# Four filler matmuls on TensorE around the turn of delta times u, in an eight-core kernel of state-space scan, experts and attention

## The chip, the cores and the metric

One Trainium2 chip (trn2), all eight NeuronCores, cores 0 to 3 on one die and 4 to 7 on the other. All cores start the same program on their own tokens and exchange nothing; the time is that of the slowest core, in device microseconds. "PE" is TensorE, "ACT" ScalarE, "DVE" VectorE, "POOL" GpSimd, "SP" SyncE.

## The reference

Input x has 4 sequences of 256 tokens and 256 features. Four residual steps follow one another; the change touches the first:

```python
x = x + tanh(g_xattn[0]) * ssm(ctx_1024, layernorm(x), ...)      # Mamba-like scan, 16 states
x = x + tanh(g_ffn[0])   * moe0(layernorm(x), ...)               # 8 experts, top 2, and a shared one
x = x + tanh(g_xattn[1]) * attention(layernorm(x), ctx_1024, ...)# 32 heads, rotary positions
x = x + tanh(g_ffn[1])   * moe1(layernorm(x), ...)               # 8 experts, top 2

# inside ssm, b sequences, e = 256 channels, n = 16 states
u = silu(conv(in_proj(h)));  B, C, dt_lo = split(x_proj_w @ u)
delta = softplus(dt_proj_w @ dt_lo + dt_proj_b)
state = state * exp(delta_t * A) + (delta_t * u_t) * B_t          # for each token t
y_t = sum_n state * C_t
```

## The kernel before

Each core computes 128 tokens, half a sequence. A core with a second half also needs the state with which its half begins. It does not scan the first half for it: the state after 128 tokens is a sum over those tokens of `exp(A * sum of later deltas) * delta * u * B`, and this sum is made with matmuls. The other half, the core's own, is scanned on DVE, two states a group.

There is no scheduler. Each engine runs the list of instructions that its own function writes, in that order, and waits on semaphores (`wait_ge`) by name. The stretch that matters here stands in `_(pe)`:

- `exponents(e, blocks)` (L1118 when recorded) makes the arguments of the exponentials, from `sums`, the running sums of delta, one half `e` of the channels at a time, four blocks of 32 tokens each. Each of its matmuls uses 32 rows of the array and writes 512 columns. The ACT function `factors(i)` (L588) takes the exponential of each block, into `factor_ready`. The banks in which the arguments stand are used twice, so `exponents(1, range(0, 2))` waits for `factor_ready` 2 and `exponents(1, range(2, 4))` for 3.
- `spread(...)` (L1123) copies four rows of B or C onto all partitions, four matmuls of 128 columns in bf16. ACT copies the result of three of them out (`widen_b`, L604), which counts `b_copied`.
- the turn of delta times u (L1147): two transposes of `du_pre` (made by POOL, L457) into `DU_T`. DVE waits for it in `step_products` (L806), eight products, one per block.
- `state_rows(e)` (L1133) makes the sum itself once four products are there (`step_ready`). ACT copies its result (L620) and one more `widen_b`, then goes on with `decays` (L599), the exponentials of the scan, behind which DVE scans.
- `keep_warm(n, spare)` (L1052): `n` filler matmuls of 128 rows, 128 columns and 512 moving columns in bf16, from a tile of zeros into a bank that nobody reads at that time. The kernel before has 43 of them, most in front of waits.

All matmuls here but fillers and spreads are of float32, and each of those shows as two instructions in the profile.

Of the kernel before, what the change touches and what calls it, by code (L numbers as in the profile page):

```python
# [95 lines left out]
def program(nc, first, dt_w, x_batch, mixer_w, x_own, consts, consts_bf, kv, wq, wout, bout, gu0, down0, gu1, down1,  # L96
            out):
    ctx = ExitStack()
    with ctx:
# [6 lines left out]
        bank = [ctx.enter_context(nc.psum_tensor(f"bank{i}", [P, 512], F32)) for i in range(8)]  # L106
# [941 lines left out]
        def _(pe):  # L1048
            def keep_warm(n, spare):

                for _ in range(n):
                    pe.matmul(spare[:, 0:FILL], warm[:, 0:P], warm[:, 0:FILL], start=True, stop=True)  # L1052
# [60 lines left out]
            def exponents(e, blocks):  # L1113
                pe.wait_ge(diag_a_ready, e + 1)
                pe.wait_ge(sums_ready, e + 1)
                for k in blocks:
                    rows = slice(k * BLOCK, (k + 1) * BLOCK)
                    pe.matmul(ARG_BANKS[4 * e + k][:, :], sums[rows, e, :], diag_a[rows, e, :, :].rearrange("p n j -> p (n j)"),  # L1118
                              start=True, stop=True).then_inc(arg_ready, 1)

            def spread(to, row, n, done):
                for j in range(4):
                    last = pe.matmul(to[:, j * T:(j + 1) * T], sel_b[:, row + n + j:row + n + j + 1].broadcast_to([96, P]), bc3[:, :],  # L1123
                                     start=True, stop=True)
                last.then_inc(done, 1)
# [16 lines left out]
            pe.wait_ge(bc_copied, 2)  # L1142
            pe.wait_ge(bc_ready, 1)
            spread(WIDE_BANK, 0, 4, b_ready)
            pe.wait_ge(du_pre_ready, 1)
            for e in range(HALVES):
                last = pe.transpose(DU_T[:, e * P:(e + 1) * P], du_pre[:, e, :], ident_f[:, :])  # L1147
            last.then_inc(du_turned, 1)
            pe.wait_ge(factor_ready, 2)
            exponents(1, range(0, 2))  # L1150
            pe.wait_ge(b_copied, 1)
            spread(WIDE_BANK, 0, 8, b_ready)
            pe.wait_ge(factor_ready, 3)
            exponents(1, range(2, 4))
            pe.wait_ge(delta_ready, 1)
# [375 lines left out]
```

## Time and profile before

| | |
|---|---|
| median of 3 runs | 110.26 us (110.24 to 110.63) |
| profiled execution | 110.34 us |
| span of its slowest core (core 1) | 108.5 us, so 1.84 us lie outside the span |
| spans of the eight cores | 106.6 to 108.5 us |
| busy on core 1: PE, ACT, DVE, POOL | 101.4, 71.4, 69.6, 46.4 us |

A span runs from a core's first instruction to its last. In a timeline row the first number is the start and the second the time from that start to the end of the last instruction of the row. Matmuls overlap one another by their pipeline, so the next row can start before that end. "PEclk" is the share of TensorE's full clock that was granted: 1.0 is 2.4 GHz and 0.5 is 1.2 GHz.

### The profile page before, as it was taken

The numbers are of one execution on the slowest core, as the hardware profiler recorded it, in microseconds if no ns is written. First come the engines' busy times: TensorE is split into PE (matmuls) and PEld (weight loads), VectorE is DVE, ScalarE is ACT, GpSimd is POOL, SyncE is SP. The second block draws the span as 40 slices with busy tenths as digits, with TensorE's granted clock in tenths as the row PEclk, the third lists the DMA queues.
The fourth block names the chain that finished last, engine by engine and source line by source line (L and its number), as shares of the span: only waits on it lengthen the run. The fifth ranks groups of instructions, "written<-read, shape, count | busy, mean of one in ns | idle before, by whom it ended". The sixth has DMA issues, their size and how long they took to land.

```text
span 108.5 us, 2235 instructions; the slowest of 8 cores (106.6 to 108.5 us)
## 1 busy us (share of the span) xinstructions
PE 101.4 (93%) x797; PEld 68.8 (63%) x797; DVE 69.6 (64%) x174; ACT 71.4 (66%) x156; POOL 46.4 (43%) x87
## 2 busy tenths in 40 slices
PE   5899989999999999999999998898899999999990
PEld 2468433568889765676769853556676675558870
DVE  1099899928999628997651148399889448743201
ACT  4477989399998067797859641789997723533310
POOL 6396569986999960694000005556420000000000
PEclk9999999599999999999999999999999999999999
DMA  2899999999999999811355400000000000000001
GB/s 37 249 138 281 272 299 333 332 305 315 270 345 354 304 322 318 302 44 37 108 139 145 145 12 0 0 6 0 0 6 0 6 0 0 3 0 0 0 3 48
DMA packets 5691, 14.86 MB, mean 137 GB/s; under 512 B 736, under 2 KB 2528, under 8 KB 5608
## 3 DMA queue, kind: packets, MB, share of 16 engines
q1 hardware_dynamic: 5680, 14.72, 44.7%
q8 instruction: 6, 0.10, 0.4%
q14 instruction: 5, 0.04, 0.1%
HBM read 14.20 MB, written 0.52 MB: 136 GB/s over the span
## 4 chain that ended last, share of the span: by engine, by line
PE 68%; ACT 13%; DVE 10%; DMA 3%; issue 2%; POOL 0%; DVEq 0%; POOLq 0%
PE bank L1235 17%; PE bank L1257 11%; ACT bank L599 5%; PE bank L1052 5%; PE bank L1196 4%; PE bank L1341 3%; DMA firsts<-in_first 3%; PE bank L1118 3%; PE bank L1246 3%; PE bank L1302 3%; PE bank L1095 2%; PE bank L1331 2%; PE bank L1133 2%; ACT room L701 2%; PE bank L1292 2%
## 5 line engine op out<-in xcount | busy, mean ns | idle before, releaser
L1235 PE MATMUL bank<-w_gu,xnt 128*128 128x384 f32 (+4 forms) x80 | 25.2, 461 | 0.1
L1235 PEld LDWEIGHTS bank<-w_gu,xnt 128*128 128x128 f32 x80 | 14.7, 189 | 8.1 <-issue 0.8
L960 DVE SCALAR_TENSOR_TENSOR experts_room<-experts_room,weight,bank 128x176 f32<-128x176 f32 (+9 forms) x25 | 7.7, 355 | 10.4 <-ACT experts_room L658 10.3
L1052 PE MATMUL bank<-warm 128*128 128x512 bf16 x43 | 12.8, 426 | 1.2 <-DVE mean_of L754 1.2
L1257 PE MATMUL bank<-w_down,experts_room 128*128 128x256 f32 (+1 forms) x56 | 13.6, 381 | 0.0
L989 DVE TENSOR_REDUCE mx<-bank 128x2 f32<-128x512 f32 x16 | 9.9, 682 | 2.6 <-PE bank L1302 2.6
L658 ACT ACTIVATE experts_room<-bank,rstd_m 128x384 f32<-128x384 f32 (+2 forms) x10 | 5.5, 553 | 9.2 <-PE bank L1235 9.2
L1257 PEld LDWEIGHTS bank<-w_down,experts_room 128*128 128x128 f32 (+1 forms) x56 | 9.9, 190 | 1.3 <-issue 0.3
L828 DVE TENSOR_TENSOR_SCAN room<-bank,room 128x512 f32<-128x512 f32 x8 | 9.4, 1214 | 0.4 <-ACT bank L599 0.4
L599 ACT ACTIVATE bank<-delta,a_neg 128x127 f32<-128x127 f32 x32 | 9.7, 364 | 0.0
L478 POOL TENSOR_TENSOR room<-room,experts_room 128x512 f32<-128x512 f32 x7 | 8.7, 1274 | 1.2 <-DVE room L828 1.0
L731 ACT ACTIVATE room<-bank 128x512 f32<-128x512 f32 x16 | 8.8, 598 | 0.6 <-PE bank L1331 0.5
L1196 PE MATMUL bank<-ident_f,room 128*128 128x128 f32 x60 | 8.4, 285 | 0.4 <-POOL room L478 0.2
L1196 PEld LDWEIGHTS bank<-ident_f,room 128*128 128x128 f32 x60 | 7.5, 191 | 1.3 <-POOL room L478 1.0
L683 ACT ACTIVATE k_stack<-consts_b 32x1024 bf16<-32x1024 bf16 x8 | 8.0, 1043 | 0.1
L468 POOL TENSOR_TENSOR room<-du,experts_room 128x512 f32<-128x512 f32 x6 | 7.5, 1273 | 0.5 <-ACT experts_room L604 0.4
L1052 PEld LDWEIGHTS bank<-warm 128*128 128x128 bf16 x43 | 4.3, 109 | 5.1 <-issue 1.4
L345 POOL TENSOR_TENSOR room<-room,cos_t 128x128 f32<-128x128 f32 x1 | 0.4, 399 | 16.0 <-ACT room L696 16.0
L701 ACT ACTIVATE room<-bank 96x512 bf16<-96x512 f32 x8 | 4.5, 592 | 2.8 <-PE bank L1292 2.6
L1331 PE MATMUL bank<-room,k_stack 128*128 128x128 bf16 x64 | 6.1, 220 | 0.2 <-DVE room L994 0.2
L1302 PE MATMUL bank<-k_stack,room 96*128 96x256 bf16 x32 | 5.9, 274 | 0.3 <-ACT room L701 0.3
L673 ACT ACTIVATE experts_room<-bank 128x384 f32<-128x384 f32 (+2 forms) x10 | 4.5, 453 | 2.0 <-PE bank L1246 1.9
(227 smaller groups left out, 188.8 us busy)
## 6 DMA issues: line engine op xcount, KB each, us to landing
w_gu<-in_gu SPq DMA_DIRECT2D x6, 768.0 KB, 14.5
w_down<-in_down SPq DMA_DIRECT2D x8, 384.0 KB, 14.7
k_stack<-scratch SPq DMA_DIRECT2D x9, 128.0 KB
w_gu<-in_gu SPq DMA_DIRECT2D x1, 777.0 KB, 9.9
w_gu<-in_gu SPq DMA_DIRECT2D x1, 776.0 KB, 15.9
w_down<-in_down SPq DMA_DIRECT2D x2, 256.0 KB, 18.8
w_gu<-in_gu SPq DMA_DIRECT2D x1, 512.0 KB, 15.2
kvs<-in_kv SPq DMA_DIRECT2D x1, 384.0 KB, 5.9
```

The costliest lines, as they stand in the source:

```text
L478: ch.then(pool.tensor_tensor(hc[:, g % 4, :, :, :], states[:, g % 4, :, :, :], of.unsqueeze(2).broadcast_to([P, 2, HALVES, T]), ALU.mult), ...
L599: ins = act.activation(to[:, j, e, 1:T], delta[:, e, 1:T], ACT.Exp, scale=a_neg[:, e, n:n + 1])
L683: ch.then(act.activation(k_stack[STACK:, heads, :], sel_head[:, heads].unsqueeze(2).broadcast_to([BLOCK, 4, L]), ACT.Copy), k_sel)
L731: ch.then(act.activation(p_exp[:, m % EXP_RING, :, :, :], S2_BANKS[m % 3][:, :].rearrange("p (h k l) -> p h k l", h=2, k=2), ACT.Exp, scal ...
L828: ch.then(dve.tensor_tensor_scan(states[:, g % 4, :, :, :].rearrange("p j e l -> p (j e l)"), DA_BANKS[g % RING][:, :], dbu[:, 2 * g:2 * g ...
L989: ch.then(dve.tensor_reduce(mx[:, 2 * m:2 * m + 2], S1_BANKS[m % 3][:, :].rearrange("p (h k) -> p h k", h=2), AX.X, ALU.max), max_done)
L1052: pe.matmul(spare[:, 0:FILL], warm[:, 0:P], warm[:, 0:FILL], start=True, stop=True)
L1196: last = pe.matmul(Y_SSM[:, e * P:(e + 1) * P], hc[:, g % 4, j, e, :], ident_f[:, :], start=False, stop=(g == GROUPS - 1), skip_group_chec ...
L1235: last = pe.matmul(banks[c % 2][:, 0:cols.stop - cols.start], xnt[:, e, :], w[:, e, cols], start=(e == 0), stop=(e == 1))
L1257: last = pe.matmul(Y_MOE[:, 0:D], ht[0:rows, c % 2, i, :], w_down[k][0:rows, c * KT + i, :], start=(c == 0 and i == 0), stop=(c == n - 1 a ...
L1302: last = pe.matmul(S1_BANKS[m % 3][:, s * L:(s + 1) * L], q_stack[0:STACK, h, :], k_stack[0:STACK, h, :], start=True, stop=True)
L1331: last = pe.matmul(S2_BANKS[m % 3][:, (2 * s + kt) * T:(2 * s + kt + 1) * T], k_stack[:, h, kt * P:(kt + 1) * P], q_stack[:, h, :], start= ...
```

## The change

Three calls of `keep_warm` are added in `_(pe)`: one filler behind the first spread of B, two behind the two transposes, and one behind the second spread of B. All write `bank[2]`. Nothing is removed, and no other engine's program changes.

```diff
             spread(WIDE_BANK, 0, 4, b_ready)
+            keep_warm(1, bank[2])
             pe.wait_ge(du_pre_ready, 1)
             for e in range(HALVES):
                 last = pe.transpose(DU_T[:, e * P:(e + 1) * P], du_pre[:, e, :], ident_f[:, :])
             last.then_inc(du_turned, 1)
+            keep_warm(2, bank[2])
             pe.wait_ge(factor_ready, 2)
             exponents(1, range(0, 2))
             pe.wait_ge(b_copied, 1)
             spread(WIDE_BANK, 0, 8, b_ready)
+            keep_warm(1, bank[2])
             pe.wait_ge(factor_ready, 3)
             exponents(1, range(2, 4))
```

On PE, from the exponents of the first half to the first state rows, the kernel before has these rows (`late` and `sums` are the operands of the exponents, `bc` of a spread, `warm` of a filler, `b_steps` of the state rows):

```order
L1118 MATMUL bank<-late,sums 128x512 x4
L1123 MATMUL bank<-bc,consts_b 128x128 x4
L1147 MATMUL bank<-ident_f,du_pre 128x128 x2
L1118 MATMUL bank<-late,sums 128x512 x2
L1123 MATMUL bank<-bc,consts_b 128x128 x4
L1118 MATMUL bank<-late,sums 128x512 x2
L1123 MATMUL bank<-bc,consts_b 128x128 x4
L1052 MATMUL bank<-warm 128x512 x2
L1133 MATMUL bank<-room,b_steps 32x128 x16
```

The two transposes, L1147, stand between the first spread and the first pair of exponents of the second half. In the changed kernel the same stretch on PE reads:

```order
L1118 MATMUL bank<-late,sums 128x512 x4
L1123 MATMUL bank<-bc,consts_b 128x128 x4
L1052 MATMUL bank<-warm 128x512
L1148 MATMUL bank<-ident_f,du_pre 128x128 x2
L1052 MATMUL bank<-warm 128x512 x2
L1118 MATMUL bank<-late,sums 128x512 x2
L1123 MATMUL bank<-bc,consts_b 128x128 x4
L1052 MATMUL bank<-warm 128x512
L1118 MATMUL bank<-late,sums 128x512 x2
L1123 MATMUL bank<-bc,consts_b 128x128 x4
L1052 MATMUL bank<-warm 128x512 x2
L1133 MATMUL bank<-room,b_steps 32x128 x16
```

No row changed its place against another; one filler stands ahead of the transposes, two behind them, and one between the second spread and the second pair of exponents.

## Rows read from the trace of the kernel before

**Rows 1.** The page: busy time of the engines and granted clock of core 1.

```profile
PE 101.4 (93%) x797; PEld 68.8 (63%) x797; DVE 69.6 (64%) x174; ACT 71.4 (66%) x156; POOL 46.4 (43%) x87
...
PEclk9999999599999999999999999999999999999999
```

**Rows 2.** Span and mean granted TensorE clock of five of the cores.

```profile
core 0: 107.5 us, clock 1.000
core 1: 108.5 us, clock 0.984
...
core 3: 106.6 us, clock 1.000
...
core 5: 107.3 us, clock 1.000
core 6: 107.6 us, clock 1.000
```

**Rows 3.** Windows of core 1: stretch, its length, busy by engine, granted clock, DMA.

```profile
18.00:19.00 1.00, 1.00 (x9) 0.51 (x6) 1.00 (x3) 1.00 (x3) 1.00 (x2) 0.78 1.00 359
19.00:20.00 1.00, 1.00 (x7) 0.18 (x8) 1.00 (x5) 0.90 (x2) 1.00 (x2) 0.50 0.94 326
...
22.00:23.00 1.00, 1.00 (x11) 0.48 (x13) 0.00 (x0) 0.86 (x3) 0.60 (x2) 1.00 1.10 359
```

**Rows 4.** Timeline of PE on core 1: start, length, instructions, idle before them.

```profile
14.78 0.40 PE L1123 MATMUL bank<-bc,consts_b 96*128 96x128 bf16 x4
15.21 0.44 PE L1147 MATMUL bank<-ident_f,du_pre 128*128 128x128 f32 x2
16.03 1.13 PE L1118 MATMUL bank<-late,sums 32*128 32x512 f32 x4 [0.38 <-ACT room L588]
...
17.42 1.13 PE L1118 MATMUL bank<-late,sums 32*128 32x512 f32 x4
18.48 0.56 PE L1123 MATMUL bank<-bc,consts_b 96*128 96x128 bf16 x4
18.83 1.06 PE L1052 MATMUL bank<-warm 128*128 128x512 bf16 x2
...
22.89 1.08 PE L1133 MATMUL bank<-room,b_steps 128*32 128x128 f32 x32
```

**Rows 5.** Timeline of PE on core 6, the same stretch of the program.

```profile
15.39 0.40 PE L1123 MATMUL bank<-bc,consts_b 96*128 96x128 bf16 x4
15.80 0.44 PE L1147 MATMUL bank<-ident_f,du_pre 128*128 128x128 f32 x2
16.68 1.13 PE L1118 MATMUL bank<-late,sums 32*128 32x512 f32 x4 [0.44 <-ACT room L588]
...
19.12 0.40 PE L1123 MATMUL bank<-bc,consts_b 96*128 96x128 bf16 x4
19.36 0.60 PE L1052 MATMUL bank<-warm 128*128 128x512 bf16 x2
...
21.13 0.81 PE L1052 MATMUL bank<-warm 128*128 128x512 bf16 x3
...
21.98 1.08 PE L1133 MATMUL bank<-room,b_steps 128*32 128x128 f32 x32
```

**Rows 6.** Timelines of ACT, DVE and POOL on core 6 beside it.

```profile
15.54 1.08 ACT L588 ACTIVATE room<-bank 128x512 f32<-128x512 f32 x2 [0.39 <-PE bank L1118]
16.51 0.60 ACT L604 ACTIVATE experts_room<-bank 128x512 f32<-128x512 f32 x1
16.98 2.09 ACT L588 ACTIVATE room<-bank 128x512 f32<-128x512 f32 x4
...
21.03 0.28 ACT L620 ACTIVATE s_t<-bank 128x128 f32<-128x128 f32 x1 [0.49 <-PE bank L1133]
...
16.47 4.35 DVE L806 TENSOR_TENSOR room<-room,bank 128x512 f32<-128x512 f32 x7
...
15.03 0.71 POOL L457 TENSOR_TENSOR du_pre<-delta_pre,u 128x256 f32<-128x256 f32 x1
```

## The prediction

> **What bounds the kernel now.** I read the page first. PE is busy for 93% of the span on the slowest core, so what is put on PE is likely to be paid for, and the clock row shows one slice of forty at half [rows 1]. Next the list of cores. The slowest core, core 1 with 108.5 us, is the only one whose clock is below 1.000; the seven others end between 106.6 and 107.6 us [rows 2]. The time is that of the slowest core, so the question is what core 1 did differently.
>
> The windows of core 1 place it: the granted clock falls within 18 to 19 us, is 0.5 (1.2 GHz) in 19 to 20, and is back at 2.4 GHz in 22 to 23 [rows 3]. Ahead of the fall the timeline of PE has, from 15.65 us on, an idle wait of 0.38 us for the exponentials of ACT, then matmuls that use only 32 of the array's 128 rows, with spreads of four short matmuls between them, and no filler until 18.83 [rows 4]. On core 6 the program is the same, with a wait of 0.44 us, and the clock held [rows 2, 5]. So the order of instructions alone does not decide it; something in which the cores differ and which these rows do not show, does. I take from this that in another execution another core, or several, can fall at this place.
>
> What a fall costs is read from two cores. From the third spread (18.48 on core 1, 19.12 on core 6) to the second state rows (22.89 and 21.98) core 1 took 4.41 us and core 6 took 2.86 [rows 4, 5]: 1.55 us. From the first pair of exponents of the second half (16.03 and 16.68) to the end of the span it is 108.5 - 16.03 = 92.47 us against 107.6 - 16.68 = 90.92 [rows 2, 4, 5]: again 1.55 us. Nothing behind this place gives any of it back, which also says what any other delay of PE at this place costs: all of it. Without its fall core 1 would have ended at 108.5 - 1.55 = 106.95 us, and core 6 would have set the time, at 107.6.
>
> **The change part by part.** Only fillers are added; I take them in the order of the program, on core 6, which would be the slowest.
>
> *The length of one filler.* Two fillers last 0.60 us and three 0.81, so one more is 0.21 us [rows 5]. A row's length has a tail under which the next row starts: the spread at 19.12 is 0.40 long and the fillers follow it at 19.36, after 0.24 [rows 5]. The tail is 0.16 us, and two fillers hold PE for 0.60 - 0.16 = 0.44 us, one for 0.22.
>
> *The first filler.* The first spread starts at 15.39, so PE is free at 15.63 [rows 5]; `du_pre` is there at 15.03 + 0.71 = 15.74 [rows 6], and the transposes start at 15.80. The filler holds PE from 15.63 to 15.85, and the transposes come 0.05 us later. Who waits for them is DVE, whose first product starts at 16.47, while the transposes end at 15.80 + 0.44 = 16.24 [rows 5, 6]: 0.23 us of cover, more than the 0.05. Cost nothing; without that cover, 0.05.
>
> *The second and third.* The transposes hold PE for 0.44 - 0.16 = 0.28 us, to 16.13; two fillers hold it to 16.57. The exponents behind them wait for `factor_ready` 2, that is for the two exponentials of ACT from 15.54 to 16.62, and start at 16.68 [rows 5, 6]. So all three fillers fit into what was a wait, with 0.11 us to spare. On core 1, with its shorter wait, the same sum is 14.78 + 0.24 + 0.22 + 0.28 + 0.44 = 15.96 against 16.03 [rows 4]. Cost nothing. If the next matmul could not start under the tails, they would end at 15.85 + 0.44 + 0.60 = 16.89 and cost 0.21; this is the upper bound, zero the lower. I take zero, since spread and fillers show the overlap in the very rows.
>
> *The fourth.* PE does not wait here. The bank that `b_copied` guards is copied by 16.51 + 0.60 = 17.11, and ACT's third exponential is the first of the four that start at 16.98 and take about 0.52 each [rows 6], done about 17.6, while PE reaches the second pair some 1.39 us (17.42 - 16.03) behind the first [rows 4], at 18.07. The filler pushes that pair, the third spread, the two old fillers and the state rows by 0.22 us. Could a wait behind it swallow the push? The state rows need four products of DVE, 16.47 + 4 x 4.35 / 7 = 18.96 us [rows 6], and PE is with its old fillers at 19.36 [rows 5]: no, PE is last, and ACT waited 0.49 us for those state rows [rows 6]. The fall has shown that such a delay goes to the end undiminished. Cost 0.22 us on every core; lower bound zero, if something downstream has slack after all, and 0.44 if the filler meets the low clock (two fillers take 1.06 us there and 0.60 else, 0.23 more for each [rows 4, 5]).
>
> *What the fillers put in the way of the fall.* The stretch ahead of it loses nearly all of its idle wait and gets 4 x 0.22 = 0.88 us of matmuls on all 128 rows among those on 32. All that the rows let me say is that the fall came behind the thinnest work of this stretch; in every later stretch of core 1 the clock row stands at full [rows 1]. I take it that with the fillers no core falls here. Gain: the slowest core is then core 6, 108.5 - 107.6 = 0.9 us earlier. The bounds are zero, if the fall stays, and 1.55 us for a core that is both latest and fallen.
>
> *The sum.* 107.6 + 0.22 = 107.8 us of span. The profiled execution has 110.34 - 108.5 = 1.84 us outside its span, so 109.66. The median of the runs shown is 0.08 below the profiled execution, so I forecast 109.6 us, 0.6% below 110.26.
>
> **The rivals.**
>
> *The fall stays, on a core like core 1.* For it: I cannot show from the rows which part of the stretch it hangs on, and the other cores had a wait as long and kept the clock. Then the change is the fourth filler alone: 110.26 + 0.22 = 110.5, up to 110.7 if that filler runs at 1.2 GHz. Against it: the stretch does change by 0.88 us of full-array work just where the fall begins. A rule of the Trainium skill stands on this rival's side (TensorE: Matmul & The Clock Gate, the section HAM oscillation — how this bites in real kernels): in its account long idle gaps between bursts make the clock drop, and the thing to do is to shorten those. By that rule a wait of 0.38 us would not have cost the clock and filling it would bring nothing, and the sum would be this rival's. The trace of core 1 speaks against the rule as the whole story, since the fall followed a wait no longer than that.
>
> *No fall in the timed runs.* The profiled execution may be the exception, and the runs behind the median free of it. Then again 110.5. Against it: a run without a fall would be 107.6 + 1.84 = 109.4, and the three runs shown lie at 110.24 to 110.63, around the profiled 110.34.
>
> *Slower: the fall stays and takes a late core.* Cores start this stretch at different times (16.03 on core 1, 16.68 on core 6 [rows 4, 5]), and a fall adds 1.55 us wherever it comes. On core 6 it gives 107.6 + 1.55 + 0.22 = 109.37, and 111.2 us in all, 0.9% slower. It decides from the point where the fallen core's undisturbed span is above about 107.1 us (107.1 + 1.55 + 0.22 + 1.84 is 110.7 to 110.8), which cores 0, 5 and 6 have [rows 2]. It needs the fillers to fail first.
>
> **How the numbers follow.** The forecast 0.75, the fall staying as it was 0.12, no fall before 0.06, the fall on a late core 0.07. The forecast's own range is 109.1 to 109.9: below, the fourth filler is absorbed and the latest core is as early as core 5 (107.3 + 1.84 - 0.08 = 109.06); above, both bounds of the fillers are paid (107.6 + 0.21 + 0.22 + 1.84 = 109.87). For the whole I take 109.2 to 110.5, which leaves out the lowest edge and the slow case and reaches to the two cases near 110.5. About 0.5% (0.55 us) is what a measurement of this kernel tells from no change; it lies at 109.71, inside the forecast's own range, and I give four fifths of the forecast to the side below. So faster 0.60, same 0.15 + 0.12 + 0.06 = 0.33, slower 0.07.
>
> **What would show it.** In the changed profile: granted clock 1.000 on all eight cores; the idle wait ahead of the first pair of exponents (0.38 to 0.44 us) down to about 0.1 or none, with that pair not later behind the first spread than before (16.68 - 15.39 = 1.29 us on core 6); the second state rows 0.22 us further behind that pair than the 5.30 us of core 6 (21.98 - 16.68); and from that pair to the end of the span 91.1 us on every core. The forecast is wrong if a core still falls in this stretch or in a new one, if the pair starts later than 1.29 us behind the spread, or if the distance to the end grows by other than 0.22 us.

## The result and the profile after

| | before | changed |
|---|---|---|
| median | 110.16 us (22 executions) | 109.52 us (22 executions) |
| lowest and highest | 109.46 and 110.63 us | 109.28 and 109.72 us |
| profiled execution | 110.34 us, slowest core 108.5 | 109.29 us, slowest core 107.5 |

The ratio of the changed kernel to the one before is 0.9957, 95% interval 0.9941 to 0.9973: 0.43% faster, with 0.27% to 0.59% in the interval, so clear of zero but below the 0.5% that the prediction took as the least change to be told. The time lies 0.08 us from the forecast of 109.6. The spread is much smaller than before, 0.44 us instead of 1.17, and it is the upper end that is gone.

In the changed kernel's page, the line of busy times and the clock, answering to [rows 1]:

```profile
PE 101.1 (94%) x801; PEld 69.0 (64%) x801; DVE 69.4 (65%) x174; ACT 71.2 (66%) x156; POOL 46.3 (43%) x87
...
PEclk9999999999999999999999999999999999999999
```

Four matmuls more, and no slice at half clock. The list of its cores, answering to [rows 2]:

```profile
core 0: 107.3 us, clock 1.000
core 1: 107.4 us, clock 1.000
...
core 3: 107.3 us, clock 1.000
core 4: 107.5 us, clock 1.000
core 5: 107.2 us, clock 1.000
core 6: 107.0 us, clock 1.000
```

All eight hold the clock, and no core stands out. In the 22 executions of the changed kernel, 176 spans of a core, the lowest mean clock is 0.998. Now the timeline of PE on its slowest core, core 4, the stretch of [rows 4, 5] (start, length, instructions):

```profile
15.05 0.40 PE L1123 MATMUL bank<-bc,consts_b 96*128 96x128 bf16 x4
15.29 0.38 PE L1052 MATMUL bank<-warm 128*128 128x512 bf16 x1
15.51 0.39 PE L1148 MATMUL bank<-ident_f,du_pre 128*128 128x128 f32 x2
15.73 0.59 PE L1052 MATMUL bank<-warm 128*128 128x512 bf16 x2
16.34 1.13 PE L1118 MATMUL bank<-late,sums 32*128 32x512 f32 x4
17.40 0.40 PE L1123 MATMUL bank<-bc,consts_b 96*128 96x128 bf16 x4
17.63 0.38 PE L1052 MATMUL bank<-warm 128*128 128x512 bf16 x1
17.94 1.13 PE L1118 MATMUL bank<-late,sums 32*128 32x512 f32 x4
...
21.86 1.08 PE L1133 MATMUL bank<-room,b_steps 128*32 128x128 f32 x32
```

The first pair of exponents starts 1.29 us behind the first spread (16.34 - 15.05), as on core 6 before, and the bracket with its idle wait is gone: the three fillers lie where PE had waited. The second state rows stand 21.86 - 16.34 = 5.52 us behind that pair, 0.22 more than before, and the end of the span 107.5 - 16.34 = 91.16 us, against 90.92 of core 6 before [rows 2, 5]. On ACT the wait for the first state rows, 0.49 us before [rows 6], has grown by the same amount:

```profile
20.91 0.28 ACT L620 ACTIVATE s_t<-bank 128x128 f32<-128x128 f32 x1 [0.71 <-PE bank L1133]
```

The chip of the first four experiments granted TensorE only 0.81 of its clock for a stretch that began near 45 us, on pairs of the cores 0 to 3 in many executions and on the cores 4 to 7 in nearly all, so their medians near 111 to 112 us are not set beside those above, and what is read from them is each core's clock.

### The profile page after: what moved, and what is told of

It is laid out like the page before. It is cut to its first block, busy times and chain, and to the rows that moved or that the text cites. A ratio compares the mean times of both kernels' runs of the same rounds, so it can differ in the third digit from the quotient of the medians.

```text
span 107.5 us, 2243 instructions; the slowest of 8 cores (107.0 to 107.5 us)
## 1 busy us (share of the span) xinstructions
PE 101.1 (94%) x801; PEld 69.0 (64%) x801; DVE 69.4 (65%) x174; ACT 71.2 (66%) x156; POOL 46.3 (43%) x87
## 4 chain that ended last, share of the span: by engine, by line
PE 72%; ACT 13%; DVE 10%; issue 2%; POOL 0%; DVEq 0%; POOLq 0%
PE bank L1238 17%; PE bank L1260 11%; PE bank L1052 8%; ACT bank L599 5%; PE bank L1199 4%; PE bank L1344 3%; PE bank L1249 3%; PE bank L1118 3%; PE bank L1305 3%; PE bank L1334 2%; PE bank L1295 2%; ACT room L701 2%; ACT room L707 2%; PE bank L1079 2%; PE bank L1095 2%
## 5 line engine op out<-in xcount | busy, mean ns | idle before, releaser
L1052 PE MATMUL bank<-warm 128*128 128x512 bf16 x47 | 14.2, 422 | 1.2 <-DVE mean_of L754 1.2
L478 POOL TENSOR_TENSOR room<-room,experts_room 128x512 f32<-128x512 f32 x7 | 8.7, 1274 | 0.3 <-issue 0.2
L468 POOL TENSOR_TENSOR room<-du,experts_room 128x512 f32<-128x512 f32 x6 | 7.5, 1280 | 0.1
```

The source lines that it names most:

```text
L478: ch.then(pool.tensor_tensor(hc[:, g % 4, :, :, :], states[:, g % 4, :, :, :], of.unsqueeze(2).broadcast_to([P, 2, HALVES, T]), ALU.mult), ...
```

## The experiments

**The kernel before, many times.** No edit.

> The kernel before, unchanged, to see the clock of every core in many executions. Theory A (the gain is the fall of the clock that no longer comes): in most executions at least one core shows a mean clock near 0.984, and the slowest core of the execution is one of them; executions without one end near 109.4 us, those with one at 109.9 to 110.6. Theory B (falls are rare and the gain has another source): at most one execution in five has such a core. Ratio to itself 1.000 in both.

Ratio 1.0025 (0.9969 to 1.0081), median 111.48 us. An execution lists the mean clock of each core; 0.984 is the mark of one fall, as on core 1 before. This chip ran the kernel before in 47 executions. Its later stretch at 0.81 leaves a mark of its own, 0.974 on cores 0 to 3, and a span with both stands at 0.956 or 0.959. So a fall is on 38 of the 188 spans of cores 0 to 3 (30 at 0.984, 8 with both), in 27 of the 47 executions. On cores 4 to 7 the stretch at 0.81 is shorter and puts nearly every span at about 0.99, and one with a fall at 0.975 or 0.976: again 38 of 188. In the profiled execution, cores 5 and 6 fell. Core 6 by windows (stretch, length, PE, PEld, DVE, ACT, POOL, clock, DMA), and its timeline of PE:

```profile
17.00:18.00 1.00, 1.00 (x8) 0.33 (x5) 1.00 (x3) 1.00 (x4) 1.00 (x2) 1.00 1.07 301
18.00:19.00 1.00, 1.00 (x7) 0.56 (x6) 1.00 (x3) 1.00 (x4) 1.00 (x1) 0.58 1.04 359
19.00:20.00 1.00, 1.00 (x10) 0.40 (x12) 1.00 (x6) 0.61 (x2) 1.00 (x3) 0.50 0.84 286
21.00:22.00 1.00, 1.00 (x18) 0.50 (x11) 0.69 (x1) 0.35 (x2) 1.00 (x1) 0.72 1.07 354
```

```profile
15.75 1.13 PE L1118 MATMUL bank<-late,sums 32*128 32x512 f32 x4 [0.38 <-ACT room L588]
...
18.19 0.61 PE L1123 MATMUL bank<-bc,consts_b 96*128 96x128 bf16 x4
18.59 1.06 PE L1052 MATMUL bank<-warm 128*128 128x512 bf16 x2
...
22.58 1.08 PE L1133 MATMUL bank<-room,b_steps 128*32 128x128 f32 x32
```

The same place, another core, and the same price: from the first pair of exponents to the second state rows it is 22.58 - 15.75 = 6.83 us, against 5.30 on core 6 before, where the clock held, so 1.53 us more (1.57 on core 5, the other that fell). What Theory A asked for of the clock is there: falls are common, and in all three cores of the kernel before whose traces show one it lies in this stretch. Theory B is out. The cleaner count comes from the chip of the last four experiments, with 31 executions of the kernel before. One, of 111.12 us, is left out: two of its cores took 109.2 and 109.3 us with a clock of 0.998, for a reason that no run shows. Of the other 30, 28 had at least one core at 0.984, 50 spans of 240 in all; the two without took 109.32 and 109.48 us, where the prediction had put such an execution at 109.4. In all 28 the slowest core was a fallen one (in one of them level with a core that held). The times of the 28 reach from 109.43 to 110.28 us, lower than the 109.9 to 110.6 of the expectation.

**Without the fourth filler.**

```diff
             spread(WIDE_BANK, 0, 8, b_ready)
-            keep_warm(1, bank[2])
             pe.wait_ge(factor_ready, 3)
```

> The changed kernel without the fourth filler, so three fillers beside the turn. Theory A: they lie in a wait and take the fall away, and the fourth only costs. Clock 1.000 on all cores, the second state rows 5.31 us behind the first pair of exponents of the second half instead of 5.52, the end 90.93 us behind it, and 109.3 us: 0.2 us below the changed kernel, 0.8% below the one before. Theory C (the fourth filler is the one that keeps the clock, as it stands among the exponents): cores still fall, and the time is that of the kernel before, 110.2 us.

Ratio 0.999 (0.992 to 1.006), median 111.95 us, which says nothing here. The clocks say it: none of 52 spans of cores 0 to 3 with the mark of a fall, where the kernel before had 38 of 188. Cores 4 to 7 agree: no span below 0.988, where the kernel before had 38 of 188 at 0.975 or 0.976. The three fillers in the wait are enough. Theory C fails in so far as it called the fourth the necessary one. The time was measured again below.

**Only the fourth filler.**

```diff
             spread(WIDE_BANK, 0, 4, b_ready)
-            keep_warm(1, bank[2])
             pe.wait_ge(du_pre_ready, 1)
...
             last.then_inc(du_turned, 1)
-            keep_warm(2, bank[2])
             pe.wait_ge(factor_ready, 2)
```

> Only the fourth filler, without the three beside the turn. Theory A: the idle wait stays and with it at least some of the falls; with the 0.22 us of the filler 110.0 to 110.5 us. Theory C: no falls, 109.5 us as the changed kernel.

Ratio 0.9971 (0.9897 to 1.0045), median 111.69 us. None of 48 spans of cores 0 to 3 with the mark, and none of cores 4 to 7 below 0.987. Here Theory A missed and Theory C had it right: the idle wait is there in full, and the clock holds. The time that either named can't be tested on this chip. Core 0, timeline of PE:

```profile
15.52 1.13 PE L1118 MATMUL bank<-late,sums 32*128 32x512 f32 x4 [0.40 <-ACT room L588]
16.58 0.40 PE L1123 MATMUL bank<-bc,consts_b 96*128 96x128 bf16 x4
16.82 0.38 PE L1052 MATMUL bank<-warm 128*128 128x512 bf16 x1
17.13 1.13 PE L1118 MATMUL bank<-late,sums 32*128 32x512 f32 x4
```

The reader is to see 0.40 us of idle time, as long as ahead of the fall on core 1 (0.38) [rows 4], and one filler of 0.22 us between the two pairs of exponents. That one filler does what the three do.

**Small fillers.** The same four places and the same 512 columns, on 32 rows and 32 columns of the array.

```diff
+            def keep_small(n, spare):
+                for _ in range(n):
+                    pe.matmul(spare[0:BLOCK, 0:FILL], warm[0:BLOCK, 0:BLOCK], warm[0:BLOCK, 0:FILL], start=True, stop=True)
...
-            keep_warm(2, bank[2])
+            keep_small(2, bank[2])
             pe.wait_ge(factor_ready, 2)
```

> The changed kernel with its four fillers at the same places and of the same length (512 moving columns), but on 32 rows and 32 columns of the array instead of 128 and 128. The wait is filled as before. If the idle wait alone brings the fall on, the clock holds and the time is 109.5 us. If the thin use of the array brings it on (my guess, since the exponents with 32 rows stand there), cores fall as in the kernel before, and with 0.22 us for the fourth filler it takes 110.4 us.

Ratio 1.0072 (1.0023 to 1.0122), median 112.09 us. Of 48 spans of cores 0 to 3, 20 fell, five of them for twice as long (0.984 on 15, 0.968 or 0.969 on five), in 11 of 12 executions, a larger share than the 38 of 188 of the kernel before. So cores fall as I had guessed, but the price was too low: 0.7% above the kernel before is 0.8 us, where the expectation had 0.22. Why the falls are more and longer was not tried. Core 5 of the profiled execution (its timeline of PE, then windows; the fillers' line is L1051, the exponents' L1122, the old fillers' L1056):

```profile
14.85 0.44 PE L1152 MATMUL bank<-ident_f,du_pre 128*128 128x128 f32 x2
15.22 0.60 PE L1051 MATMUL bank<-warm 32*32 32x512 bf16 x2
15.75 1.13 PE L1122 MATMUL bank<-late,sums 32*128 32x512 f32 x4
16.81 0.40 PE L1127 MATMUL bank<-bc,consts_b 96*128 96x128 bf16 x4
17.14 0.38 PE L1051 MATMUL bank<-warm 32*32 32x512 bf16 x1
17.45 1.75 PE L1122 MATMUL bank<-late,sums 32*128 32x512 f32 x4
```

```profile
18.00:19.00 1.00, 1.00 (x4) 0.00 (x0) 1.00 (x2) 0.49 (x1) 1.00 (x2) 0.50 1.01 341
...
24.00:25.00 1.00, 1.00 (x22) 0.57 (x24) 0.23 (x1) 1.00 (x5) 1.00 (x2) 0.67 1.01 332
```

There is no idle wait in front of the pair at 15.75, and PE is busy throughout; yet the clock falls within the second pair, which takes 1.75 us instead of 1.13, and comes back only in 24 to 25. Set against the run before it, this settles which of two things the fall hangs on: the wait filled with 32x32 work does not help, and the wait left open with 128x128 work near it does. So what counts is whether there is some work on the full array in the stretch, and not whether PE is busy. Two things stay open: the small fillers use fewer rows and also fewer columns, and no run changes one of these alone; and nothing here says why, with the same program on every core, only one span in five falls.

**The price of the fourth, measured on one chip.** The changed kernel again, and the version without the fourth filler, with the same runs of the kernel before.

> The changed kernel again, as the measure for the three that share its chip. Theory A: no core-execution falls to 1.2 GHz around the turn; where no other limit of the clock shows, a core ends 91.15 us behind its first pair of exponents of the second half. If this chip grants 13/16 of the clock later in the program, as the last one did, it does so here as well.

> The three fillers without the fourth, again, beside the changed kernel. Theory A: again no fall, and every undisturbed core ends 90.93 us behind its first pair, 0.22 us earlier than in the changed kernel; ratio to the changed kernel 0.998 if the clock is not limited later. Theory D (the limit seen on the last chip from 45 us on comes more often the less the clock falls early): the share of executions with a core at 0.974 is the same as in the changed kernel and above that of the kernel before.

The changed kernel: ratio 0.9978 (0.9957 to 0.9998), median 109.62 us. Three fillers: 0.9948 (0.9930 to 0.9966), median 109.30 us. No core fell in either, in 12 executions each, and none was held at 0.81, so Theory D could not be tried on this chip. The slowest core of the three-filler version, core 5, timeline of PE:

```profile
15.34 0.40 PE L1123 MATMUL bank<-bc,consts_b 96*128 96x128 bf16 x4
15.57 0.38 PE L1052 MATMUL bank<-warm 128*128 128x512 bf16 x1
15.79 0.39 PE L1148 MATMUL bank<-ident_f,du_pre 128*128 128x128 f32 x2
16.01 0.59 PE L1052 MATMUL bank<-warm 128*128 128x512 bf16 x2
16.62 1.13 PE L1118 MATMUL bank<-late,sums 32*128 32x512 f32 x4
...
21.93 1.08 PE L1133 MATMUL bank<-room,b_steps 128*32 128x128 f32 x32
```

From the pair to the second state rows it is 21.93 - 16.62 = 5.31 us, and to the end 107.6 - 16.62 = 90.98: the numbers of the kernel before without a fall. So three fillers cost nothing, and the fourth costs 0.22 us of each core for a clock that the three already hold. The mean of all core spans agrees, 107.20 us with the fourth (without the one execution at 111.16 us) and 106.94 us with three, 0.26 apart; the medians are 0.32 apart.

**Taking old fillers out.** With the clock safe, the two old fillers in front of the first state rows lie on the same path.

```diff
             pe.wait_ge(factor_ready, 4)
-            keep_warm(2, bank[6])
             state_rows(0)
```

> Three fillers beside the turn, and the two old fillers in front of the first state rows left out. Theory A: those two are on PE's path as the fourth is, 0.43 us, and the three alone hold the clock: no fall, the second state rows 4.88 us behind the first pair instead of 5.31, undisturbed cores end 0.4 us earlier, 0.6 us below the changed kernel. Rival: the old two also keep the clock; then cores fall and it is about 110.2 us on an undisturbed chip. Second rival: the products of DVE or the decays of ACT take over the wait and only part of the 0.43 us comes through.

And the three in front of the first turn of the state as well:

```diff
             pe.wait_ge(factor_ready, 8)
-            keep_warm(3, bank[2])
             state_turn(0)
```

> As the last, and the three old fillers in front of the first turn of the state left out as well. They stand behind the last spread of B, so ACT's decays do not wait for them, while the turn of the state and the second state rows do. If the decays of ACT set the end, the time is that of the last kernel within 0.1 us; if the turn of the state does, up to 0.6 us less. No fall expected in either.

Without the two: ratio 0.9935 (0.9912 to 0.9959), median 109.10 us. Without the five: 0.9944 (0.9915 to 0.9972), 109.07 us. No core fell in 8 and in 12 executions. The mean of all core spans is 106.71 and 106.72 us, 0.23 below the 106.94 of the three fillers. Of the 0.43 us about half came through, and the further three brought nothing that can be told from zero. Where it went is in the timelines of the slowest core of the first of them, core 4; ACT, then POOL, then PE:

```profile
20.38 0.28 ACT L620 ACTIVATE s_t<-bank 128x128 f32<-128x128 f32 x1
...
21.17 2.39 ACT L599 ACTIVATE bank<-delta,a_neg 128x127 f32<-128x127 f32 x8
```

```profile
20.38 4.98 POOL L468 TENSOR_TENSOR room<-du,experts_room 128x512 f32<-128x512 f32 x4
25.32 6.19 POOL L478 TENSOR_TENSOR room<-room,experts_room 128x512 f32<-128x512 f32 x5
```

```profile
16.45 1.13 PE L1118 MATMUL bank<-late,sums 32*128 32x512 f32 x4
...
26.64 1.16 PE L1197 MATMUL bank<-ident_f,room 128*128 128x128 f32 x8 [0.74 <-POOL room L478]
```

ACT no longer waits for PE, the bracket is gone, and its decays start 21.17 - 16.45 = 4.72 us behind the pair of exponents, 0.43 earlier than with the three fillers (5.15). But POOL is busy from 20.38 on without a gap and starts its products with C (L478) only behind its products with B (L468), at 25.32. PE takes up the first of these products 26.64 - 16.45 = 10.19 us behind the pair. With the three fillers it was 10.18, on core 5 of that run:

```profile
26.80 1.16 PE L1198 MATMUL bank<-ident_f,room 128*128 128x128 f32 x8 [0.31 <-POOL room L478]
```

The idle time of PE in front of this row has grown by the same 0.43 us: here nothing of the gain is left, and only further on does part of it show, with the end of the span 107.1 - 16.45 = 90.65 us behind the pair instead of 90.98. So something else took over the wait, as the second rival had it, but it is POOL and neither of the two engines that the rival named. Without the five, PE on its slowest core, core 5, waits in front of the second state rows as well, for the products of DVE:

```profile
21.53 1.08 PE L1133 MATMUL bank<-room,b_steps 128*32 128x128 f32 x32 [0.62 <-DVE room L806]
```

On the other seven cores this wait is 0.25 to 0.29 us. So the three fillers taken out there had lain in a wait too, which says why they brought nothing. These two are the fastest versions, level with each other within what can be told, and 0.5 us below the changed kernel on the same chip.

## Why the prediction was right, and where it was not

*The bound and the fall.* Right. The kernel's time was set by a core whose clock had fallen, in 28 of 30 executions, and the fall is gone with the change: no core of 22 executions on the first chip and 12 on another fell.

*The first three fillers at nothing.* Right, with the numbers forecast: 1.29 us from spread to pair, the wait gone.

*The fourth at 0.22 us, undiminished to the end.* Right: 5.30 us became 5.52, the end moved to 91.16 us behind the pair where 91.1 was forecast, and taking the filler out gives 90.98 back.

*The gain from the fall, 0.9 us.* This is the term that was mis-sized, and with it the chance: I gave 0.60 to a change of more than 0.5%, and it is 0.43%. The 0.9 was the difference between the fallen core and the next in one execution. Over the 30 executions of the kernel before on one chip I took 1.55 us off each span at 0.984 and compared the slowest cores: the mean difference is 0.60 us. Less 0.22 that is 0.38 us or 0.35%, near what was measured there (0.22%, between 0.02% and 0.43%) and on the first chip (0.43%). That the forecast of 109.6 came within 0.08 us is in part luck: the medians of the two kernels lie further apart, by 0.64 us, than the ratio of 0.9957 makes of them (0.47 us).

*Which core falls.* I took it as open whether a late core could fall, and the slower rival rested on that. The spans of the 30 executions say that the fallen cores are those that end early: 108.02 us on average, so 106.47 without the fall, against 107.04 for those that held. This is an estimate that takes 1.55 us off every fallen span; the three falls of this kernel in traces cost 1.53 to 1.57. By it no execution had its fall on the core that would have been the latest anyway, and the largest difference that the falls made to an execution is 1.10 us, not the upper bound of 1.55. Why the cores that end early fall more often was not tried and stays open.

*No fall before.* The rival was a real case, but a rare one: 2 of 30 executions.

*The fillers against the wait or against the thin work.* I had left open which part of the stretch the fall hangs on, and in the expectations leaned to the wait for the case of the fourth filler alone. Wrong there: one filler on the full array among the exponents holds the clock with the wait left open. The rule weighed in the prediction (the Trainium skill, TensorE: Matmul & The Clock Gate, the section HAM oscillation — how this bites in real kernels), that long idle gaps are what drops the clock, does not describe this kernel: with small fillers PE was busy throughout and fell more often (20 of 48 spans against 38 of 188), and with the fourth filler alone it had its wait of 0.40 us and did not fall.

*That the path passes on everything.* It holds for a delay. For a gain it does not: of 0.43 us taken off PE about half arrived, since POOL comes last then. The prediction's sum did not need that, as the change only adds to PE.

## What to carry to other kernels

When one core of eight is a per cent slower than the rest, read the clock of each core before reading its instructions, and read it in many executions: one profile tells the mechanism but not the average gain, which here was two thirds of what the one profile showed (0.60 of 0.9 us, ahead of the price of the fourth filler). A filler is free where the engine waits and costs its full length where it does not, so put it into the wait, make it use the whole array, and then see which older fillers on the path have lost their work.

## What the runs showed of the hardware

- TensorE fell to 1.2 GHz within or just behind the second pair of exponents, matmuls that use 32 of the 128 rows each, while it was busy (core 5 with small fillers: the row at 17.45, 1.75 us instead of 1.13). Fillers on 32x32 did not prevent it (20 of 48 spans fell), one filler on 128x128 of 0.22 us did (0 of 48).
- The chip of the first four experiments granted pairs of the cores 0 to 3 0.81 of the clock from about 45 us on, for some 15 us, and cores 4 to 7 for some 5 us. In the profile of the kernel before, core 2 by windows:

```profile
44.00:45.00 1.00, 1.00 (x4) 0.57 (x4) 0.96 (x3) 0.98 (x3) 1.00 (x1) 1.00 0.64 255
45.00:46.00 1.00, 1.00 (x4) 0.59 (x3) 1.00 (x4) 1.00 (x2) 1.00 (x1) 0.89 0.34 135
50.00:51.00 1.00, 1.00 (x4) 0.50 (x3) 0.00 (x0) 0.00 (x0) 0.00 (x0) 0.81 0.89 262
60.00:61.00 1.00, 1.00 (x8) 0.94 (x8) 0.00 (x0) 0.43 (x3) 0.00 (x0) 0.87 0.37 148
```

  It ended at 110.1 us, core 0 at 107.6. The Trainium skill (TensorE: Matmul & The Clock Gate, Part 1) tells of such a grant of 13/16 for a whole die once three of its cores run dense matmuls; the value agrees with the 0.81 here, but cores 0 and 1 of the same die kept 1.000 in this execution.
- In those runs the mark of this limit on cores 0 to 3, 0.974 or with a fall 0.956 to 0.959, was on 32 of 52 spans with three fillers (one of them at 0.971), on 22 of 48 with the fourth alone, on 62 of 188 of the kernel before, and on none of 48 with small fillers. The less the clock falls early, the more often it seems to be limited later; but the two cores of a pair go together, so the counts are of fewer cases than they seem. The chip of the last four experiments showed no such limit, so this was not tested.
